# A two-layer graph, mixer and expert network on one core: the routing rewritten, turns evacuated by banks

### Which function is being tuned?

```python
def _L0_ffn_ref(x, gate_w, gate_b, w1, b1, w2, b2, gamma, beta):
    gate_logits = x @ gate_w + gate_b                   # 625 x 16
    topk_vals, topk_idx = jax.lax.top_k(gate_logits, 2)
    topk_w = jax.nn.softmax(topk_vals, axis=-1)
    h = jax.nn.relu(jnp.einsum('bsh,ehf->bsef', x, w1) + b1)
    expert_out = jnp.einsum('bsef,efh->bseh', h, w2) + b2
    sel = jnp.take_along_axis(expert_out, topk_idx[:, :, :, None], axis=2)
    y = x + jnp.sum(topk_w[..., None] * sel, axis=2)
    # layer norm of y, times gamma, plus beta
...
x = x + gnn(norm(x)) + mix(norm(x));  x = x + ffn(norm(x))     # layer 0
x = x + gnn1(norm(x)) + mix1(norm(x)); x = x + ffn1(norm(x))   # layer 1, 8 dense experts
```

### What was edited?

- The gate rows are multiplied and added on GpSimd instead of VectorE.
- The counts have matmuls and a semaphore of their own, ahead of those of the ranks. The number of overflow tiles is found by comparing the count with 1 to 4 tile sizes and adding up, and their running sum by one scan instruction in place of four shifted additions. Several copies and conversions between whole numbers and floats are left out, and the list of row numbers is written as it leaves PSUM (moe_in has one row more, so that 0 may stand for an empty slot).
- The one-hots of the slots are made for 7 and 3 columns instead of 5 and 5. The bias matmuls stand behind the inversion instead of behind the degrees; one half of the degrees goes behind them, and its reading and the addition of beta behind the first two tile copies. The list of experts per tile is made behind the row lists. GpSimd starts to gather after the first row list.
- A turn puts two row tiles in each bank. ScalarE evacuates the first bank after four transposes and the last after ten; VectorE the second after eight. All seven turns change.

```diff
+HOTS = [(0, 7), (7, 2 * NT)]
+
+BIAS_AT = [[(7, 0), (7, 1), (1, 0), (1, 1), (0, 0)], [(7, 0), (7, 1), (6, 0), (6, 1), (5, 0)]]
...
-        moe_in = nc.dram_tensor("moe_in", (N, D), F32, kind="Internal").ap()
+        moe_in = nc.dram_tensor("moe_in", (1 + N, D), F32, kind="Internal").ap()
...
-            pool.wait_ge(S("rows_placed"), 2)
-            pool.wait_ge(S("moe_in_stored"), 32)
+            pool.wait_ge(S("picked_ready"), 1)
+            pool.wait_ge(S("weights_ready"), 1)
+            own.link(pool.tensor_tensor(share, pick.rearrange("p k t e -> p (k t) e"),
+                                        tw[:, 2:4, :].rearrange("p k t -> p (k t)").unsqueeze(2)
+                                        .broadcast_to([TP, 2 * NT, 16]), ALU.mult))
+            pool.tensor_tensor(gate[:], share[:, 0:NT], share[:, NT:2 * NT], ALU.add).then_inc(S("gate_ready"), 1)
+            pool.wait_ge(S("rows_placed"), 1)
+            pool.wait_ge(S("moe_in_stored"), 48)
...
+                if j == 0:
+                    pool.wait_ge(S("rows_placed"), 2)
...
+                act.wait_ge(S("rows_turned"), 10 * TURNS.index(name) + 4)
+                act.activation(dst[:, :, 0:2 * TP], ps[:, bank, 0:4 * TP].rearrange("p (c n) -> p c n", c=2), ACT.Identity)\
+                    .then_inc(S("T_by_act"), 1)
                 act.wait_ge(S("rows_turned"), 10 * TURNS.index(name) + 10)
-                act.activation(dst[:, :, 0:4 * TP], ps[:, bank:bank + 2, 0:4 * TP], ACT.Identity)\
-                    .then_inc(S("T_by_act"), 1)
+                act.activation(dst[:, :, 4 * TP:N], ps[:, bank + 2, 0:2 * TP].rearrange("p (c n) -> p c n", c=2),
+                               ACT.Identity).then_inc(S("T_by_act"), 1)
...
+                dve.wait_ge(S("rows_turned"), 10 * TURNS.index(name) + 8)
+                dve.tensor_copy(dst[:, :, 2 * TP:4 * TP], ps[:, bank + 1, 0:4 * TP].rearrange("p (c n) -> p c n", c=2))\
+                    .then_inc(S("T_by_dve"), 1)
                 dve.wait_ge(S("rows_turned"), 10 * TURNS.index(name) + 10)
-                dve.tensor_copy(dst[:, :, 4 * TP:N], ps[:, bank, 0:2 * TP].rearrange("p (c n) -> p c n", c=2))\
-                    .then_inc(S("T_by_dve"), 1)
...
-            own.link(dve.tensor_copy(topf[:], topi[:, :, 0:2]))
             dve.wait_ge(S("constants_ready"), 4)
-            for k in range(2):
-                own.step(tt(pick[:, k], expert_ids[:].unsqueeze(1).broadcast_to([TP, NT, 16]),
-                            topf[:, :, k].unsqueeze(2).broadcast_to([TP, NT, 16]), ALU.is_equal))
-            own.settle()
+            own.link(tt(pick, expert_ids[:].unsqueeze(1).unsqueeze(1).broadcast_to([TP, 2, NT, 16]),
+                        topi[:, :, 0:2].rearrange("p t k -> p k t").unsqueeze(3).broadcast_to([TP, 2, NT, 16]),
+                        ALU.is_equal))
             tt(picked[:], pick[:, 0], pick[:, 1], ALU.add).then_inc(S("picked_ready"), 1)
 
             dve.wait_ge(S("top_exp"), 1)
             own.link(tsc(tw[:, 2, :], tw[:, 1, :], 1.0, None, ALU.add))
             own.link(dve.reciprocal(tw[:, 2, :], tw[:, 2, :]))
-            own.link(tt(tw[:, 3, :], tw[:, 1, :], tw[:, 2, :], ALU.mult))
-            for k in range(2):
-                own.step(tt(place[:, k], pick[:, k], tw[:, 2 + k, :].unsqueeze(2).broadcast_to([TP, NT, 16]), ALU.mult))
-            own.settle()
-            tt(gate[:], place[:, 0], place[:, 1], ALU.add).then_inc(S("gate_ready"), 1)
-
-            dve.wait_ge(S("gate_ready"), 1)
+            tt(tw[:, 3, :], tw[:, 1, :], tw[:, 2, :], ALU.mult).then_inc(S("weights_ready"), 1)
+
+            spare, upto, shift, base = [tiles[:, k, :] for k in range(4)]
+            dve.wait_ge(S("counted"), 1)
+            own.link(stt(out=over, in0=ps[0:TP, 6, 128:144].unsqueeze(2).broadcast_to([TP, 16, 4]), scalar=1.0 / SLOT,
+                         in1=tile_ids[:, 1:5].unsqueeze(1).broadcast_to([TP, 16, 4]), op0=ALU.mult, op1=ALU.is_gt))
+            own.link(dve.tensor_reduce(spare, over, AX, ALU.add))
+            own.step(dve.tensor_tensor_scan(upto, spare, spare, 0.0, ALU.add, ALU.max))
+            own.link(stt(out=shift, in0=spare, scalar=1.0 - E0, in1=expert_ids[:], op0=ALU.add, op1=ALU.add))
+            own.step(tt(base, upto, shift, ALU.subtract))
+
             dve.wait_ge(S("ranked"), 1)
-            own.link(tsc(tiles_i[:], ps[0:TP, 6, 128:144], -1.0, 0.0, ALU.add, ALU.max))
-            own.link(tsc(tiles_i[:], tiles_i[:], 7, None, ALU.logical_shift_right))
-            own.link(dve.tensor_copy(tiles[:, 0, 16:32], tiles_i[:]))
-            own.link(dve.tensor_copy(tiles[:, 2, 16:32], tiles[:, 0, 16:32]))
-            for k, shift in enumerate((1, 2, 4, 8)):
-                src, dst = tiles[:, k % 2, :], tiles[:, (k + 1) % 2, :]
-                own.link(tt(dst[:, 16:32], src[:, 16:32], src[:, 16 - shift:32 - shift], ALU.add))
-            upto = tiles[:, 0, 16:32]
-            own.link(tt(tiles[:, 2, 16:32], upto, tiles[:, 2, 16:32], ALU.subtract))
+            rank = ps[0:TP, 5, 0:NT * 16].rearrange("p (t n) -> p t n", t=NT)
+            own.step(stt(out=place[:, 0], in0=expert_ids[:].unsqueeze(1).broadcast_to([TP, NT, 16]),
+                         scalar=float(SLOT), in1=rank, op0=ALU.mult, op1=ALU.add))
+            own.link(tsc(place[:, 1], rank, float(SLOT), float(SLOT), ALU.is_ge, ALU.mult))
+            own.link(tt(place[:, 1], place[:, 1], base.unsqueeze(1).broadcast_to([TP, NT, 16]), ALU.mult))
+            own.link(tt(place[:, 0], place[:, 0], place[:, 1], ALU.add))
+            own.link(tt(placed, pick, place[:, 0].unsqueeze(1).broadcast_to([TP, 2, NT, 16]), ALU.mult))
+            with nc.allow_low_precision(reason="one whole number and zeros"):
+                own.link(dve.tensor_reduce(slot_i[:, 0, :].rearrange("p (k t) -> p k t", k=2), placed, AX, ALU.add))
+            own.step(tsc(slot_i[:, 1, :], slot_i[:, 0, :], 7, None, ALU.logical_shift_right))
+            own.link(tsc(slot_i[:, 2, :], slot_i[:, 0, :], SLOT - 1, None, ALU.bitwise_and))
+            own.link(tt(tile_hot, tile_ids[:].unsqueeze(1).broadcast_to([TP, 2 * NT, MT]),
+                        slot_i[:, 1, :].unsqueeze(2).broadcast_to([TP, 2 * NT, MT]), ALU.is_equal))
+            tt(tile_hot, tile_hot, choice_ids[:].unsqueeze(2).broadcast_to([TP, 2 * NT, MT]), ALU.mult)\
+                .then_inc(S("tile_hot_ready"), 1)
+            for a, b in HOTS:
+                tt(row_hot[:, a:b, :], row_ids[:].unsqueeze(1).broadcast_to([TP, b - a, SLOT]),
+                   slot_i[:, 2, a:b].unsqueeze(2).broadcast_to([TP, b - a, SLOT]), ALU.is_equal)                    .then_inc(S("hot_ready"), 1)
+
+            dve.wait_ge(S("inverted"), 1)
+            src = ps[:, 3, 0:MT]
+            own.step(tsc(slot_m[:, 0, :], src, float(N) + 0.5, -float(N), ALU.is_gt, ALU.mult))
+            own.link(tsc(slot_m[:, 1, :], src, 0.5, None, ALU.is_lt))
+            tt(from_row[:], src, slot_m[:, 0, :], ALU.add).then_inc(S("rows_placed"), 1)
+            own.link(tt(slot_m[:, 1, :], slot_m[:, 1, :], spare_ids[:], ALU.mult))
+            tt(to_row[:], src, slot_m[:, 1, :], ALU.add).then_inc(S("rows_placed"), 1)
...
-            rank = ps[0:TP, 6, 0:NT * 16].rearrange("p (t n) -> p t n", t=NT)
-            own.step(stt(out=tiles[:, 1, 16:32], in0=tiles[:, 2, 16:32], scalar=float(E0 - 1), in1=expert_ids[:],
-                         op0=ALU.add, op1=ALU.subtract))
-            own.step(stt(out=place[:, 0], in0=expert_ids[:].unsqueeze(1).broadcast_to([TP, NT, 16]),
-                         scalar=float(SLOT), in1=rank, op0=ALU.mult, op1=ALU.add))
-            own.link(tsc(place[:, 1], rank, float(SLOT), float(SLOT), ALU.is_ge, ALU.mult))
-            own.link(tt(place[:, 1], place[:, 1], tiles[:, 1, 16:32].unsqueeze(1).broadcast_to([TP, NT, 16]), ALU.mult))
-            own.link(tt(place[:, 0], place[:, 0], place[:, 1], ALU.add))
-            own.link(tt(place[:, 1], place[:, 0], pick[:, 1], ALU.mult))
-            own.link(tt(place[:, 0], place[:, 0], pick[:, 0], ALU.mult))
-            own.link(dve.tensor_reduce(slot[:, 0, :].rearrange("p (k t) -> p k t", k=2), place, AX, ALU.add))
-            own.link(dve.tensor_copy(slot_i[:, 0, :], slot[:, 0, :]))
-            own.step(tsc(slot_i[:, 1, :], slot_i[:, 0, :], 7, None, ALU.logical_shift_right))
-            own.link(tsc(slot_i[:, 2, :], slot_i[:, 0, :], SLOT - 1, None, ALU.bitwise_and))
-            own.link(dve.tensor_copy(slot[:, 1:3, :], slot_i[:, 1:3, :]))
-            own.link(tt(tile_hot, tile_ids[:].unsqueeze(1).broadcast_to([TP, 2 * NT, MT]),
-                        slot[:, 1, :].unsqueeze(2).broadcast_to([TP, 2 * NT, MT]), ALU.is_equal))
-            tt(tile_hot, tile_hot, choice_ids[:].unsqueeze(2).broadcast_to([TP, 2 * NT, MT]), ALU.mult)\
-                .then_inc(S("tile_hot_ready"), 1)
-            for k in range(2):
-                z = slice(k * NT, (k + 1) * NT)
```

(143 more changed lines are left out.)

### What did one profiled run look like?

How to read it: one execution, slowest core, us unless ns; L and a number is a source line. 1 busy time by engine, 2 the same in 40 slices (tenths; PEclk the granted TensorE clock), 3 DMA queues, 4 the chain that set the end, 5 groups by cost and what they waited for, 6 DMA issues and landing times.

```text
span 685.6 us, 10908 instructions
## 1 busy us (share of the span) xinstructions
PE 608.5 (89%) x3673; PEld 516.2 (75%) x3673; DVE 389.7 (57%) x997; ACT 251.4 (37%) x461; POOL 115.6 (17%) x202
## 2 busy tenths in 40 slices
PE   3999687999799989998979999963998888999996
PEld 3959575699768975898658999951575676899995
DVE  5969798744464545675572221237249068467763
ACT  0040106666466646565002233210101500465571
POOL 2000041300000000111123555421001013012100
PEclk9999989999899998999878999995999999899999
DMA  8300000220006000101614999915000001021201
GB/s 208 150 20 0 1 0 6 87 78 1 1 0 192 7 0 0 63 1 51 218 27 123 334 359 373 297 64 142 1 0 1 0 1 46 1 79 61 92 0 37
DMA packets 42056, 53.53 MB, mean 78 GB/s; under 512 B 6693, under 2 KB 32754, under 8 KB 41897
## 3 DMA queue, kind: packets, MB, share of 16 engines
q1 hardware_dynamic: 39362, 46.45, 21.4%
q0 software_dynamic: 2400, 6.56, 3.0%
q10 hardware_dynamic: 260, 0.09, 0.1%
HBM read 48.53 MB, written 4.56 MB: 77 GB/s over the span
## 4 chain that ended last, share of the span: by engine, by line
PE 55%; issue 20%; DVE 17%; ACT 3%; DMA 2%; POOL 2%; DVEq 0%; POOLq 0%; SPq 0%; ACTq 0%
PE ps L1727 9%; PE ps L1584 7%; PE ps L1593 6%; PE ps L1329 5%; PE ps L1740 4%; PE ps L1322 4%; PE ps L1635 3%; PE ps L1315 3%; PE ps L1518 3%; PE ps L1473 2%; PE ps L1462 2%; POOL gneg L432 1%; PE ps L1433 1%; DVE oh_dst L741 1%; DMA vs<-moe_out 1%
## 5 line engine op out<-in xcount | busy, mean ns | idle before, releaser
L923 DVE CUSTOM_DVE_ANT_0 big<-ps,logc 125x628 f32<-125x628 f32 x60 | 48.7, 811 | 54.1 <-PE ps L1452 51.7
L1329 PE MATMUL ps<-oh_src,oh_dst 125*125 125x314 bf16 x425 | 62.9, 312 | 16.9 <-DVE oh_dst L741 16.9
L1329 PEld LDWEIGHTS ps<-oh_src,oh_dst 125*125 125x125 bf16 x425 | 60.0, 145 | 19.6 <-issue 12.7
L1473 PE MATMUL ps<-vs,big 125*125 125x64 f32 x600 | 73.8, 271 | 0.0
L1473 PEld LDWEIGHTS ps<-vs,big 125*125 125x125 f32 x600 | 73.6, 192 | 0.0
L566 ACT ACTIVATE big<-big,gneg 125x628 f32<-125x628 f32 x60 | 49.2, 820 | 53.3 <-POOL gneg L432 53.3
L604 ACT ACTIVATE big<-ps,b_moe 128x128 f32<-128x128 f32 x100 | 28.5, 368 | 75.3 <-PE ps L1584 75.3
L1093 DVE COPY big<-ps 128x256 f32<-128x256 f32 x25 | 10.6, 424 | 71.9 <-PE ps L1593 49.9
L1462 PE MATMUL ps<-ident,big 125*125 125x125 f32 x300 | 45.8, 283 | 4.8 <-ACT big L573 4.5
L1518 PE MATMUL ps<-w_g,ident 128*128 128x512 f32 x50 | 30.7, 756 | 19.5 <-DVE ve_lny L690 16.6
L1462 PEld LDWEIGHTS ps<-ident,big 125*125 125x125 f32 x300 | 37.7, 189 | 8.0 <-issue 5.6
(11 more groups left out here) (347 smaller groups left out, 1190.2 us busy)
## 6 DMA issues: line engine op xcount, KB each, us to landing
ring<-in_moe_w SPq DMA_DIRECT2D x18, 512.0 KB, 6.1
spare<-in_moe_w SPq DMA_DIRECT2D x16, 512.0 KB, 6.4
ring<-in_ffn_w SPq DMA_DIRECT2D x24, 256.0 KB, 3.2
gw<-in_moe_w SPq DMA_DIRECT2D x8, 512.0 KB, 5.4
gw<-in_gw SPq DMA_DIRECT2D x3, 1024.0 KB
rows<-in_rows SPq DMA_DIRECT2D x1, 2375.0 KB
logc<-in_moe_w SPq DMA_DIRECT2D x4, 512.0 KB, 5.9
big<-in_moe_w SPq DMA_DIRECT2D x4, 512.0 KB, 6.3
```

The source lines that it names most:

```text
L923: dve.tensor_tensor_reduce(out=halves(probs[n % 3]), in0=pair(2 * (n % 2), TP), in1=halves(logc[:, n % NT, :]), scale=0.125, scalar=-3.0e3 ...
L1329: ins = mm(ps[0:TP, t, 0:HALF], oh_dst[:, u, t * TP:(t + 1) * TP], oh_src[:, u, 0:HALF], start=first, stop=last, skip_group_check=not (fir ...
L1473: last = mm(ps[0:TP, 6 + h % 2, t * 64:(t + 1) * 64], probs_T[n % 2][:, s, :], vs[:, s, h * 64:(h + 1) * 64], start=(s == 0), stop=(s == N ...
```

### How long did it take before?

| | |
|---|---|
| median of 3 runs | 685.69 us (684.8 to 685.74) |
| profiled execution | 687.4 us, span 685.6 us |
| TensorE busy | 608.5 us, 89% |
| VectorE busy | 389.7 us, 57% |
| ScalarE busy | 251.4 us, 37% |
| GpSimd busy | 115.6 us, 17% |
| DMA | 53.53 MB, mean 78 GB/s |
| from the last norm ahead of the routing to the first expert matmul | about 335 to 361.25 us |
| expert tiles | 361.25 to 456.66 us |

### What was expected?

It took the stretch from the third attention layer to the first expert tile, where nothing overlaps, as the bound. Earlier first tile 5.6, clock 2.0 and turns 1.5 sum to 9.1 us, so 676.6 us, between 673.5 and 680.5.

### Did it help?

The edit saved 1.3% of the run time.

The changed kernel took 675.0 us (median of 4 runs, 672.69 to 681.02) against 685.25 us, a ratio of 0.9868 with a 95% interval of 0.984 to 0.9897. The prediction was 676.6 us.

A forecast was written before the change was run, and what follows sets the result against it.

The forecast's parts named there:

- shorter path: Between third attention layer and first expert tile: inversion about 3.2 us earlier, first expert matmuls near 355.6 instead of 361.25, 5.6 us.
- The second gather was to bound the first tile: Ahead of the first tile: 4.0 us from issue to transpose, second transpose pair near 355.3, bias matmuls and beta inside or behind.
- the danger that the prediction named: Ahead of first transpose: low clock, degrees and bias rows 10 us, two ScalarE evacuations dearer; about 687.5 us; slower given 0.02.
- I expect the clock mostly to hold: TensorE through the first tile: closely following work mostly holds the clock, 2.0 us more by the end of that tile.
- The other turns: Evacuation in two parts at m1, x3, y1, x2, g1: some 0.5 us less where nothing else is late, 1.5 us in sum.

### Why was the prediction right, and where not?

The kernel became 10.25 us faster (685.25 to 675.0 us); 9.1 us, to 676.6, had been predicted. The main cause is that the first expert tile starts earlier and at full clock. From the turn ahead of the routing to the first expert result the kernel before needs 33.90 us and the changed one 26.42, which is 7.5 of the 10.25 us. The 87.4 us of expert tiles behind it are bound by TensorE and the same length in both traces (369.25 to 456.64, 361.87 to 449.26), so nothing of this is given back.

These 7.5 us can be split, as an estimate from two more kernels. The old kernel with idle matmuls added took 31.41 us for the stretch, of which 1.7 are a fall of the clock ahead of the added ones (three idle steps in 4.37 instead of 2.67 us). Without it, at a clock of 1.00 throughout, the old routing takes 29.7 us. The new routing with the old turns took 25.48 at a clock of 1.00. So the shorter path is worth 4.2 us and the low clock had cost the old kernel 4.2; the new turn adds 0.4, and a fall of the clock that the changed kernel still has takes 1.4 back (7.5 in all before rounding).

- **The shorter path, predicted at 5.6 us to the first expert matmul: the size right, its cause in part the clock.** It measured 5.2 us behind the turn (25.90 to 20.67). The inversion ended at 348.34 us, where it was said to come near 348.9, and the first gather went out at 349.18 (349.8 was said). But the sum counted the 4.61 us of bias matmuls as path, and 2.3 of them were the low clock: they take 2.35 us at 1.00. At an equal clock the path to the first result is 4.2 us shorter. The bias matmuls, the degrees and beta put back in their old places alone cost 3.1 us of the stretch and 5.0 us of the median (680.04 us).
- **The second gather was to bound the first tile: half right.** It did so with the old turns put back, issued at 353.14 and landed 3.80 us later. In the changed kernel it was the second half of the degrees, 4.60 us at a mean granted clock of 0.63, where 2.91 is its length at 1.00. This is the first half of the danger that the prediction named, that the clock falls ahead of the first transpose. Degrees and bias matmuls then took 6.9 us in front of it, not the 10 of that danger.
- **"I expect the clock mostly to hold", 2.0 us: the size right, the hold not.** The clock fell for a shorter time, and earlier. The first tile's matmuls took 2.02 us instead of 3.75, and from the first expert matmul to the first result it is 5.75 us instead of 8.00, 2.25 us less. Idle matmuls in the old kernel, which kept the clock at 1.00 from the ranks on, shortened the stretch by 2.5 us net without touching the lists. The Trainium skill, "TensorE: Matmul & The Clock Gate", section "Terms", puts the penalty at the throttled time times the share of the clock that is withheld. The degrees agree: at a mean of 0.63 over 4.60 us, 0.37 × 4.60 = 1.7 us is withheld, and 4.60 − 2.91 is 1.7.
- **The other turns, "m1 and x3 0.5 each, y1 0.25, x2 0.2, g1 nothing", 1.5 us in sum: the term that was wrong.** (m1 is the turn in the first mixer, x2 that at the start of the second layer, y1 that ahead of the second mixer's first matmuls, g1 that of the second graph branch, x3 that ahead of the dense experts.) The four behind the experts gave 0.39 (x2), 0.17 (y1), 0.13 (g1) and 0.35 (x3), 1.04 us in sum. m1 gave nothing: there VectorE, not the wait of TensorE, is on the chain, and its evacuation holds the chain for 0.47 us where it held it for 0.33, since VectorE now moves 500 columns and not 250. The turn ahead of the routing, which the sum left out, gave 0.4.
- **What the prediction did not have: where else the clock falls.** Behind the y1 turn, the first 32 matmuls took 10.38 and 10.42 us in two traces of the old kernel, and 8.71 to 8.73 in the changed kernel and five variants. The new turns alone were worth 3.5 us, over twice the sum of their waits. That 1.7 us is a place where the clock falls, not a wait. With the new routing and the old turns the fall only moved: 16 us further on, 40 matmuls took 12.53 us instead of 10.85. With idle matmuls added to the old kernel it was gone from both places. So it cannot be credited to one part of the change.

In sum 7.5 + 1.04 + 1.7 = 10.2 us, against the measured 10.25. That it fits so closely is chance. The changed kernel's own runs lie 8 us apart, and its trace is 11.4 us shorter than one trace of the old kernel and 8.1 us shorter than the other: from the x3 turn to the end these took 104.2 and 101.4 us, and the changed kernel 103.8. There is luck in the forecast too. Its 5.6 + 2.0 us match the measured 7.5, although the path was worth less and the clock more than it said, and the clock did fall.

What stays open: ahead of the routing the old kernel ran at the low clock from 325 us on (0.50 up to 330 us), with twelve idle passes taking 6.82 us on the chain right ahead of the turn, and the changed kernel did not. But the changed kernel had reached the first mixer's turn 2.15 us later, so both began the stretch together. Where such short falls land in the light stages (near 90, 190, 260, 325 and 580 us) differs from kernel to kernel, and one trace each does not settle what they add.

### What carries over to other kernels?

In a stretch where small operations of several engines alternate, price the path and the clock apart: rearranging took about 4.2 us off the path at equal clock, and added idle matmuls were worth 2.5 us of the stretch by themselves. Check that the clock was equal from the first piece of the stretch on before two kernels are subtracted; 1.7 us stood outside the part that the edit had aimed at. Work that nobody waits for (bias rows, sums for a later layer) belongs inside a wait for a DMA, in an amount that also fits when TensorE runs at half speed; here 2.91 us of degrees became 4.60 and took the gather's place as the bound. An idle matmul helps only where TensorE truly waits. Behind the degrees a step of them was 0.86 us on the chain and kept nothing up, and three steps that were already there grew from 2.67 to 4.37 us on the chain when the clock was low.

### What did the runs show of the hardware?

- The granted clock can stay low through work that is back to back. In both traces of the old kernel it fell to 0.50 (1.2 GHz) while TensorE had next to nothing to do between the gate transposes and the bias matmuls. It stayed there through 4.6 us of back-to-back bias matmuls, 2.45 us of light work and 3.75 us of the first tile. With five idle steps in the gaps it stayed at 1.00 (2.4 GHz) from the ranks on. With one of them in the gap of the changed kernel it fell all the same.
- It can also fall without a long pause. In the changed kernel the clock fell near 351 us, 3 us into back-to-back work (10 inversion, 10 bias matmuls and the first of the degrees); its longest pause since 338 us was 0.96 us, ahead of the inversion.
- The Trainium skill, "TensorE: Matmul & The Clock Gate", section "The HAM clock gate", says that the place of the transition varies with the chip's own phase at the start of a kernel. No run here tells that phase from the shifts that the edits themselves make. The degrees, 4.60 and 2.91 us long in two kernels with the same order of work there, would agree. In two traces of one kernel, the old one, the clock fell at the same places up to 575 us, and the traces parted only behind that.
- The second gather of 128 rows took 3.7 to 4.0 us from its issue on GpSimd to the transposes that it released, in four kernels (3.72, 3.84, 4.03 and 4.05).
- Evacuating PSUM costs by columns with a fixed part: ScalarE 0.38, 0.59 and 1.00 us for 250, 500 and 1,000 columns, VectorE 0.42 and 0.68 for 250 and 500. The table in the Trainium skill, "VectorE: DVE Perf Modes", section "The TRN2 errata", gives for n columns, without a faster mode, 172 + n cycles at 1.2 GHz and 120 + n at 0.96 GHz. As an estimate that is 0.35, 0.56 and 0.98 us, and 0.39 and 0.65; the trace agrees to 0.03 us. Two ScalarE parts run 0.97 us in sum against 1.00 though they move 750 columns and not 1,000, because the fixed part is paid twice; the other 250 went over to VectorE.
